# Back-transformation of eigenvectors: panels' triangles squared in two pairs, V times the inverse formed once a panel, panels applied in two column halves

**Trace summary.** One profiled execution on the slowest core, in us unless ns is written; L12 is line 12 of the kernel. 1 busy time (PEld: TensorE's weight loads), 2 busy tenths in 40 slices (PEclk: granted clock), 3 DMA queues, 4 the chain that ended last, 5 costly groups with the idle time before them and its releaser, 6 DMA issues. The chain is left out here.

```text
span 6685.5 us, 109379 instructions
## 1 busy us (share of the span) xinstructions
PE 5302.8 (79%) x33047; PEld 3780.1 (57%) x33047; DVE 4555.0 (68%) x26992; ACT 2314.4 (35%) x7376; POOL 93.3 (1%) x128
## 2 busy tenths in 40 slices
PE   4666788888877769969899995995573689976999
PEld 4555566666666535446566662663351367745676
DVE  7888888888888863359999998778445333345333
ACT  2222222222222224529598893110020133311333
POOL 0000000000000000000000000000000000000000
PEclk9999999999999999969999997997786889986999
DMA  1000000000000000010000000000010000000000
GB/s 47 2 2 2 2 3 5 3 4 4 3 4 4 4 21 13 7 54 4 5 6 5 6 3 8 1 1 1 1 51 1 13 0 0 0 10 14 0 0 25
DMA packets 27827, 56.64 MB, mean 8 GB/s; under 512 B 6185, under 2 KB 16834, under 8 KB 25538
## 3 DMA queue, kind: packets, MB, share of 16 engines
q1 hardware_dynamic: 27330, 50.79, 2.2%
HBM read 38.20 MB, written 12.58 MB: 8 GB/s over the span
## 5 line engine op out<-in xcount | busy, mean ns | idle before, releaser
L2007 DVE SCALAR_TENSOR_TENSOR f_ACC<-f_yp,f_CG,f_ACC 128x128 f32<-128x128 f32 x1024 | 288.4, 344 | 461.6 <-DVEq L2005 461.6
L1952 PEld LDWEIGHTS f_yp<-f_W,f_hs 128*128 128x128 f32 x4096 | 490.1, 192 | 92.5 <-issue 91.8
L1886 PE MATMUL f_hp<-f_rows,f_W 128*128 128x512 f32 x1024 | 532.3, 602 | 4.8 <-ACT U L1896 2.7
L1983 ACT ACTIVATE f_hs<-f_hp,f_b 128x512 f32<-128x512 f32 x512 | 347.6, 685 | 539.9 <-ACTq L1982 539.9
L710 PE MATMUL h_small<-h_part,ones 128*128 128x2 f32 x1024 | 300.8, 363 | 294.1 <-DVE h_jd L579 198.1
L1054 ACT ACTIVATE e_XD<-e_X,e_scal 128x60 f32<-128x60 f32 x2048 | 527.7, 333 | 17.5 <-DVEq L918 15.7
L655 ACT ACTIVATE h_VW<-h_v,h_s 128x8 f32<-128x8 f32 (+3 forms) x512 | 154.9, 302 | 1082.4 <-DVE h_s L417 1082.4
L1942 PE MATMUL f_hp<-f_XT,f_W 128*128 x1024 | 484.5, 601 | 33.1 <-PEq L2236 33.1
L703 PEld LDWEIGHTS h_ax<-h_XM,h_parts 128*128 128x128 bf16 x11520 | 481.0, 114 | 40.9 <-issue 40.9
L1952 PE MATMUL f_yp<-f_W,f_hs 128*128 128x128 f32 x4096 | 493.5, 275 | 0.0
L710 PEld LDWEIGHTS h_small<-h_part,ones 128*128 128x128 f32 x1024 | 256.8, 312 | 414.7 <-DVE h_jd L579 287.2
(11 more groups left out here) (715 smaller groups left out, 11303.0 us busy)
## 6 DMA issues: line engine op xcount, KB each, us to landing
f_S<-in_f_W SPq DMA_DIRECT2D x64, 128.0 KB, 2.3
X<-in_x SPq DMA_DIRECT2D x1, 4096.0 KB, 16.4
held<-g0e_HL SPq DMA_DIRECT2D x16, 256.0 KB, 2.0
g_HL<-held SPq DMA_DIRECT2D x16, 256.0 KB, 2.8
f_W<-in_f_W SPq DMA_DIRECT2D x2, 2048.0 KB
spill<-f_xts SPq DMA_DIRECT2D x16, 256.0 KB, 2.0
f_rows<-spill SPq DMA_DIRECT2D x16, 256.0 KB, 2.6
f_W<-in_f_W SPq DMA_DIRECT2D x4, 1024.0 KB
```

Source lines behind the costliest of these rows:

```text
L1886: nc.tensor.matmul(self.hp[s % 3][:, :], self.W1[:, e, j * P:(j + 1) * P], self.rows[:, g % 2, :], start=True, stop=True).then_inc(self.h_ ...
L1952: ins = nc.tensor.matmul(yp[:, u % 2, k, :], hs[:, u % 2, c, k * P:(k + 1) * P], W2[:, u * UC + c, :], start=(c == 0), stop=(c == UC - 1))
L1983: nc.scalar.activation(hs[:, u % 2, c, :], hp[:, u % 2, c, :], func, bias=b1[:, u * UC + c:u * UC + c + 1]).then_inc(hs_full, 1)
L2007: ins = V_.scalar_tensor_tensor(ACC[:, k, :], yp[:, u % 2, k, :], CG[:, k * E + e:k * E + e + 1], ACC[:, k, :], ALU.mult, ALU.add)
```

**Old kernel.**

| | us |
|---|---|
| median of 3 executions | 6687.58 (6683.04 to 6689.84) |
| the profiled execution | 6687.53 |
| its span, first to last instruction | 6685.5 |
| the back-transformation block, within the span | 4667.61 to 4784.72 |

**Computes.**

```python
L = jnp.diag(deg) - A
L_norm = d_inv_sqrt[:, None] * L * d_inv_sqrt[None, :]
_, U = jnp.linalg.eigh(L_norm)
agg = jnp.einsum('mn,bnd->bmd', U.T, features)
h = jax.nn.relu(agg @ W1 + b1)
out = h @ W2 + b2
return jnp.einsum('nm,bmd->bnd', U, out)
```

**Modification.** The same algebra in another order, with ACT taking a part and with a semaphore for each kind of hand-over in place of the two counters:

- The Gram matrices come first, in two pairs of panels (h = 0, 1), then the transposes of `Z`; `Z` is copied to `U` by ACT (two blocks) and DVE (two blocks). DVE makes the masked triangles pair by pair.
- The squaring rounds run pair by pair: PE squares pair 0, then pair 1; ACT copies each pair's `pw` and `pwT` in one instruction of 512 columns; DVE adds each pair's product into `X`, which is the transpose of what was kept before. The last round squares only `pwT`. In rounds 1 to 4 the PE also transposes one panel of V, which ACT copies to `VT`, which takes the room of `Z`.
- V_p T is formed once for each panel after the inverse: four products of 512 columns into `WT`, so the product Y and its copy are gone from the panels' loop.
- In the panels' loop the 512 columns of `U` are worked on in two halves c of 256: M of half 0, M of half 1, then V_p T M of half 0 and of half 1. ACT copies M, DVE subtracts one half (4 x 256 columns) at a time.
- `U` is transposed in two halves; ACT copies two blocks of `UT` and DVE two.
- The block holds 20 semaphores in place of 3.

```diff
             PT = ctx.enter_context(nc.psum_tensor("q_PT", [P, NB, N], F32))
             PG = ctx.enter_context(nc.psum_tensor("q_PG", [P, 4, N], F32))
-            VT, M = sb("VT", [P, N]), sb("M", [P, N])
-            Y = sb("Y", [P, N])
-            pw, pwT, XT = sb("pw", [P, 2, NB, P]), sb("pwT", [P, 2, NB, P]), sb("XT", [P, 2, NB, P])
+            HALF, SQ = NB // 2, 6
+            WIDE = HALF * P
+            M, WT, VT = sb("M", [P, N]), sb("WT", [P, NB, N]), Z
+            PW, X = sb("PW", [P, 2, 2, 2 * WIDE]), sb("X", [P, 2, WIDE])
             up, lw = sb("up", [P, P]), sb("lw", [P, P])
-            pe_done, v_done, made = sem("pe_done"), sem("v_done"), sem("made")
...
+            masks, gram_out, z_out, u_in, pw_out, pw_in = (sem(k) for k in ("masks", "gram_out", "z_out", "u_in", "pw_out", "pw_in"))
+            x_out, x_in, vt_out, vt_in, wt_out, wt_in = (sem(k) for k in ("x_out", "x_in", "vt_out", "vt_in", "wt_out", "wt_in"))
+            m_out, m_in, d_out, u_less, ut_out = (sem(k) for k in ("m_out", "m_in", "d_out", "u_less", "ut_out"))
+            u_dve = sem("u_dve")
+            wt_dve = sem("wt_dve")
+            pw_first = sem("pw_first")
+            two = lambda ap: ap.rearrange("p (n m) -> p n m", n=HALF)
...
-                    turn = Count()
...
+                    for h in range(2):
+                        for i in range(HALF):
+                            ks = slice((h * HALF + i) * P, (h * HALF + i + 1) * P)
+                            for ib in range(NB):
+                                ins = nc.tensor.matmul(PG[:, h, i * P:(i + 1) * P], V[:, ib, ks], V[:, ib, ks], start=(ib == 0),
+                                                       stop=(ib == NB - 1))
+                        ins.then_inc(gram_out, 1)
+                    for ib in range(NB):
+                        for jb in range(NB):
                             ins = nc.tensor.transpose(PT[:, ib, jb * P:(jb + 1) * P], Z[:, jb, ib * P:(ib + 1) * P], C.ident[:, :])
...
-                    pe.wait_ge(v_done, turn.next())
+                        ins.then_inc(z_out, 1)
                     for r in range(SQ):
...
+                        for h in range(2):
+                            if r == 0:
+                                pe.wait_ge(pw_first, 2 * h + 2)
+                            else:
+                                pe.wait_ge(pw_in, 2 * (r - 1) + h + 1)
+                            for i in range(HALF):
+                                pw, pwT = PW[:, a, h, i * P:(i + 1) * P], PW[:, a, h, WIDE + i * P:WIDE + (i + 1) * P]
+                                if r < SQ - 1:
+                                    nc.tensor.matmul(PG[:, h, i * P:(i + 1) * P], pwT, pw, start=True, stop=True)
+                                ins = nc.tensor.matmul(PG[:, h, WIDE + i * P:WIDE + (i + 1) * P], pw, pwT, start=True, stop=True)
+                            ins.then_inc(pw_out, 1)
+                        if 1 <= r <= NB:
+                            pn = r - 1
+                            if pn < HALF:
+                                pe.wait_ge(u_in, pn + 1)
+                            else:
+                                pe.wait_ge(u_dve, pn - HALF + 1)
+                            for ib in range(NB):
+                                ins = nc.tensor.transpose(PT[:, pn, ib * P:(ib + 1) * P], V[:, ib, pn * P:(pn + 1) * P], C.ident[:, :])
+                            ins.then_inc(vt_out, 1)
+                        for h in range(2):
+                            pe.wait_ge(pw_in, 2 * r + h + 1)
+                            pe.wait_ge(x_in, 2 * r + h + 1)
+                            for i in range(HALF):
+                                ins = nc.tensor.matmul(PG[:, 2 + h, i * P:(i + 1) * P], PW[:, b, h, WIDE + i * P:WIDE + (i + 1) * P],
+                                                       X[:, h, i * P:(i + 1) * P], start=True, stop=True)
+                            ins.then_inc(x_out, 1)
+                    pe.wait_ge(vt_in, NB)
+                    pe.wait_ge(x_in, 2 * SQ + 2)
...
                     for pn in range(NB - 1, -1, -1):
+                        nc.tensor.matmul(PT[:, pn, :], X[:, pn // HALF, (pn % HALF) * P:(pn % HALF + 1) * P], VT[:, pn, :], start=True,
+                                         stop=True).then_inc(wt_out, 1)
+                    for turn, pn in enumerate(range(NB - 1, -1, -1)):
...
+                        for c in range(2):
+                            cs = slice(c * WIDE, (c + 1) * WIDE)
+                            if turn > 0:
+                                pe.wait_ge(u_less, 2 * (turn - 1) + c + 1)
+                            for ib in range(NB):
+                                ins = nc.tensor.matmul(PG[:, c, 0:WIDE], V[:, ib, ks], U[:, ib, cs], start=(ib == 0), stop=(ib == NB - 1))
+                            ins.then_inc(m_out, 1)
+                        if turn == 0:
+                            pe.wait_ge(wt_in, 1)
+                            pe.wait_ge(wt_dve, NB - 1)
+                        for c in range(2):
+                            pe.wait_ge(m_in, 2 * turn + c + 1)
+                            for ib in range(NB):
+                                at = (ib % 2) * WIDE
+                                ins = nc.tensor.matmul(PT[:, 2 * c + ib // 2, at:at + WIDE], WT[:, pn, ib * P:(ib + 1) * P],
+                                                       M[:, c * WIDE:(c + 1) * WIDE], start=True, stop=True)
+                            ins.then_inc(d_out, 1)
+                    for c in range(2):
+                        pe.wait_ge(u_less, 2 * (NB - 1) + c + 1)
+                        for mb in (2 * c, 2 * c + 1):
+                            for ib in range(NB):
+                                ins = nc.tensor.transpose(PG[:, (mb + 2) % NB, ib * P:(ib + 1) * P], U[:, ib, mb * P:(mb + 1) * P],
+                                                          C.ident[:, :])
+                            ins.then_inc(ut_out, 1)
...
+                @block.scalar
+                def _(act):
+                    for ib in range(HALF):
+                        act.wait_ge(z_out, ib + 1)
+                        nc.scalar.copy(U[:, ib, :], PT[:, ib, :]).then_inc(u_in, 1)
+                    for r in range(SQ):
+                        b = (r + 1) % 2
+                        part = slice(0 if r < SQ - 1 else WIDE, 2 * WIDE)
+                        for h in range(2):
+                            act.wait_ge(pw_out, 2 * r + h + 1)
+                            nc.scalar.copy(PW[:, b, h, part], PG[:, h, part]).then_inc(pw_in, 1)
+                        if 1 <= r <= NB:
+                            act.wait_ge(vt_out, r)
+                            nc.scalar.copy(VT[:, r - 1, :], PT[:, r - 1, :]).then_inc(vt_in, 1)
+                    act.wait_ge(wt_out, 1)
+                    nc.scalar.copy(WT[:, NB - 1, :], PT[:, NB - 1, :]).then_inc(wt_in, 1)
+                    for k in range(2 * NB):
+                        act.wait_ge(m_out, k + 1)
+                        c = k % 2
+                        nc.scalar.copy(M[:, c * WIDE:(c + 1) * WIDE], PG[:, c, 0:WIDE]).then_inc(m_in, 1)
+                    for mb in (0, 2):
+                        act.wait_ge(ut_out, mb + 1)
+                        nc.scalar.copy(UT[:, mb, :], PG[:, (mb + 2) % NB, :]).then_inc(u_in, 1)
+                    act.wait_ge(u_in, HALF + 2)
...
+                    wide = lambda m: m[:, :].unsqueeze(1).broadcast_to([P, HALF, P])
+                    dve.wait_ge(masks, 2)
+                    for h in range(2):
+                        gram = two(PG[:, h, 0:WIDE])
+                        dve.wait_ge(gram_out, h + 1)
+                        V_.tensor_tensor(two(PW[:, 0, h, 0:WIDE]), gram, wide(up), ALU.mult).then_inc(pw_first, 1)
+                        V_.tensor_tensor(two(PW[:, 0, h, WIDE:2 * WIDE]), gram, wide(lw), ALU.mult).then_inc(pw_first, 1)
+                        dve.wait_ge(pw_first, 2 * h + 1)
+                        V_.tensor_tensor(two(X[:, h, :]), wide(C.ident), two(PW[:, 0, h, 0:WIDE]), ALU.subtract).then_inc(x_in, 1)
+                    for ib in range(HALF, NB):
+                        dve.wait_ge(z_out, ib + 1)
+                        V_.tensor_copy(U[:, ib, :], PT[:, ib, :]).then_inc(u_dve, 1)
...
+                        for h in range(2):
+                            dve.wait_ge(x_out, 2 * r + h + 1)
+                            dve.wait_ge(x_in, 2 * r + h + 1)
+                            V_.tensor_tensor(X[:, h, :], X[:, h, :], PG[:, 2 + h, 0:WIDE], ALU.add).then_inc(x_in, 1)
+                    for k, pn in enumerate(range(NB - 2, -1, -1)):
+                        dve.wait_ge(wt_out, k + 2)
+                        V_.tensor_copy(WT[:, pn, :], PT[:, pn, :]).then_inc(wt_dve, 1)
+                    for k in range(2 * NB):
+                        c = k % 2
+                        u = U[:, :, c * WIDE:(c + 1) * WIDE]
+                        dve.wait_ge(d_out, k + 1)
```

(20 more changed lines are left out.)

73 lines of the change are left out of this document (2 added, 71 removed).

**Outcome.** Change in run time: -0.73%.

| | before | after |
|---|---|---|
| median of 4 executions | 6688.71 (6683.04 to 6690.97) | 6638.49 (6635.71 to 6642.11) |
| the profiled execution | 6687.53 | 6637.04 |
| its span | 6685.5 | 6634.9 |
| the block, within the span | 4667.61 to 4784.72 | 4668.91 to 4730.01 |

The ratio of the times is 0.9927, 95% interval 0.9909 to 0.9944. The change makes the kernel 50 us faster; the forecast was 6632, 55 us, with a range of 6625 to 6648. The block came out as forecast.

What follows compares the result with a forecast made beforehand. The block was taken as bound by its chain of hand-overs; 7.9 + 19.0 + 3.4 + 27.5 + 3.3 = 61.1 us, with clears 62.0, against 117.1. 6687.5 - 55.1 gives 6632 us, range 6625 to 6648.

Steps and rivals of the forecast that it cites:

- What bounds the block: In the 117.11 us block before the change, no engine is busy throughout; its chain of PE-DVE hand-overs sets its length.
- Opening: Start of the block, Gram products and transposes of Z without a stop on PE: 7.9 us, between 6.9 and 10.2.
- Inverse: The five squaring rounds with copies moved to ACT, 3.25 us a middle round: 19.0 us against 40.14.
- V times the inverse: New on the path between inverse and panels' loop: 8 instructions of 512 columns, 3.4 us.
- Panels: Four turns of the panels' loop in halves, 6.87 us each, waits covered: 27.5 us against 57.56.
- Transposes: End of the block, from the last panel product through transposing U in halves to the last copy: 3.3 us.
- Exit: Behind the block, 17 more semaphores are cleared at 0.056 us each: 0.95 us on the path.
- Sum: The block takes 61.1 us, with the clears 62.0, against 117.1; the kernel's time becomes 6632 us.
- Slower: Stages behind the block meet more half clock; with 140 us more of it the kernel takes 6702 us; chance 0.02.
- the clock did not fall in the inverse: Rival: the clock falls to half in the squaring rounds, 19.0 us become about 35, time 6648 us; chance 0.06.
- The halves do hide the subtraction: Rival claimed the opposite: DVE's subtraction in the panels' loop takes 2.3 us, costing 4.3 us, time 6636; chance 0.09.
- The change does what it says: Rival claimed the opposite: PE still waits at each half in inverse and loop, 22 us, time 6654; chance 0.03.

**Why the prediction held, step by step.**

- *What bounds the block* (hand-overs between PE and DVE): right. Undoing two of the ways in which hand-overs are covered brought PE's waits back, 13.6 and 5.7 us. The half clock had a part beside them, some 12 us by the estimate above. The sum has it, since it prices inverse and panels at full clock, but its text counts three falls in the rounds before; there were four, from 4683.24, 4700.31, 4707.13 and 4713.96 us.
- *Opening*: 7.9 forecast, 7.97 measured. I had taken a value between a rise after 3.5 us and none; it rose at 5.40. That the size is right is partly luck, a choice between two ends. (The "32 products" of the prices are the 32 instructions of 16 products; the sum counts them so.)
- *Inverse*: 19.0 against 18.7. Pair 1's copy was waited for in the first round alone (0.18 us), and a round took 3.17 instead of 3.25; the last addition cost 0.61.
- *V times the inverse*: 3.4 against 3.51. *Panels*: 27.5 against 27.62, the subtraction 1.22 and the copy of M 0.37 us as priced, no wait of PE in the loop. *Transposes*: 3.3 against 3.30. *Exit*: 0.95 against 0.86 to the next stage's first row, 0.92 between the barriers.
- *Sum*: 55.1 forecast, 55.1 measured for block and exit; 50.2 between the medians.
- **The step that was wrong**: "what it loses in length the whole kernel loses". The sum took all other stages as unchanged, and those behind the block became 3.3 us longer against one profile before and 5.9 against the other. I had the mechanism, as the rival named *Slower*, at 70 us and a chance of 0.02; it came at a twentieth to a twelfth of that size, and beside the forecast gain rather than in place of it. It should have stood in the sum, as a term of either sign. The range of 6625 to 6648 was wide enough for it, though it was not drawn for that.
- The argument against that rival was wrong too. I said that three executions within 6.8 us had each met the swings in their own way. They need not: in the changed kernel's two profiles every stage behind the block repeated to 0.02 us, and they differ only ahead of it; in the two of the kernel before, the attention's two stages summed to 68.0 us both times, while the rest behind the block differed by 2.6. Where the 11 us between the fastest and the slowest of the eight executions arose is not known, since neither has a profile.
- *Rivals*: the clock did not fall in the inverse (1.00 throughout); with the pairs undone it fell once, right behind it. The halves do hide the subtraction. The change does what it says.
- *What would show it wrong* named a later stage whose length moved by more than a few us. None did by that much; the losses are 1.0 to 1.5 us each in three places, and I was right to look for them, and wrong to set that bound so high.
- What stays open: where the other 35 us of the 56 went piece by piece (ACT's copies, V's transposes in the waits, the opening, and the clock in each of them) was not tried singly.

**What to carry to other kernels.**

A block that is bound by hand-overs is priced well from the rows of before: lay its work out on the engine that is to become the bound, and check each hand-over against the work that lies beside it; here this came out within 0.3 us a step. The stages behind an edit are a term of the sum of their own: several us of either sign, since the clock's swings fall elsewhere. In the changed kernel's two profiles they came out alike, so more executions need not average them away. Before tuning a step, ask what it needs: the inverse needed only V, which is ready early in the block ahead, and moving it there took 25.6 us off the block and 27 off the kernel.

**What the runs showed of the hardware.**

- A stage's length depends on the moment at which TensorE's clock falls and rises against its start, and a shift of 0.6 us moved a fall by 2.8 us against the stage (from -0.75 to +2.06), which then took 22.94 us instead of 23.97.
- A loop in which DVE, PE and ACT hand tiles on to each other took 30.11 or 31.05 us for the same work, and which one depended on the place of the instructions in their engines' streams; changing PE's alone did not switch it. Why is open.
- POOL's 256-column products, which took 1.07 to 1.64 us, slowed DVE's steps beside them from 0.69 us to between 1.03 and 1.10.
- Transposes bring the clock up as products do: it rose 5.36 us after PE's start with 16 transposes in front, 5.40 with products alone, and elsewhere after 3.50 us of nothing but transposes.
